# Values projected once per token, router logits as extra columns, x transposed a step earlier, q and k in three rounded products

## The edit

The values of a token are projected once, with 136 columns: `w_v` carries the router's weights as eight more, so the product also gives the logits of x. ScalarE then copies rows of it to the windows' places. `w_o` carries Wo @ router as eight more columns, so that the output projection gives the attention's part of the logits; VectorE adds the two and corrects for the mean, in place of the transposes `turn_x1` and the products `logits`. x of step i+3 is transposed and copied at the end of step i, not at turn 0 of step i+1. For steps 2 to 15, q and k are three fp32r products of rounded parts and rests; ScalarE rounds x (`xt_round`), GpSimd subtracts (`turned_low`). The two banks are one tile, so that a product of 136 columns lies in each half bank. Cut to its core:

```diff
-UNITS = [(0, 64), (128, 192), (256, 320), (384, 448), (32, 96), (288, 352), (160, 416)]
+UNITS = [(0, 64), (128, 192), (256, 320), (384, 448), (32, 96), (160, 416), (288, 352)]
...
+                def turned_low(k, par):                       # GpSimd
+                    pool.wait_ge(xt_high, k - 1)
+                    settle(pool)
+                    pool.tensor_tensor(xt_hl[:, 1, :], xt_sb[:, par, :], xt_hl[:, 0, :].bitcast(F32),
+                                       ALU.subtract).then_inc(xt_low, 1)
...
+                    if there(i + 3):                          # end of GpSimd's step
+                        turned_low(i + 3, 1 - par)
...
+                def xt_round(k, par):                         # ScalarE
+                    act.wait_ge(xt_ready, k + 1)
+                    after(act, qk_ps, 2 * k)
+                    settle(act)
+                    act.copy(xt_hl[:, 0, :], xt_sb[:, par, :]).then_inc(xt_high, 1)
...
+                def values_of(par, units, quarter, a, src, tiles, rows=32):
+                    dst = slice(32 * quarter, 32 * quarter + rows)
+                    return act.copy(v_sb[dst, par, units, :, a, 0:D],
+                                    quarter_ps[32 * src:32 * src + rows, tiles, 0:P].rearrange("p t (h d) -> p t h d", d=D))
...
+                def v_copy(k, par, part):
+                    if part == 0:
+                        act.wait_ge(v_ps, k + 1)
+                        after(act, pv_done, NU * (k - 1))
+                        act.copy(x_logit[:, k % 2, :, :], quarter_ps[:, :, DM:WIDE])
+                        for a in range(2):
+                            values_of(par, slice(0, TT), 2 * a, a, 2 * a, slice(0, TT), 64)
+                    elif part == 1:
+                        for quarter in range(2):
+                            values_of(par, slice(TT, NU), quarter, 0, quarter + 1, slice(0, 3))
+                    else:
+                        values_of(par, slice(4, 7, 2), 2, 1, 3, slice(0, 3, 2))
+                        values_of(par, slice(4, 7, 2), 3, 1, 0, slice(1, 4, 2))
+                        values_of(par, slice(5, 6), 2, 1, 1, slice(3, 4))
+                        values_of(par, slice(5, 6), 3, 1, 2, slice(3, 4)).then_inc(v_copied, 1)
...
-                        if u == 0 and there(i + 2):           # ScalarE's step, after the exponential of unit u
-                            xt_copy(i + 2, par)
...
-                        if u == 2 and there(i + 1):
-                            v_copy(i + 1, 1 - par, 0)
+                        if 2 <= u < 5 and there(i + 1):
+                            v_copy(i + 1, 1 - par, u - 2)
                         if u == 3 and there(i + 2):
                             scratch_free(act, i + 2)
                             store_half(act, i + 2, par, 1, range(2, C))
-                        if u == (2 if last else 3) and not first:
-                            x1_copy(i - 1, 1 - par)
...
-                    if there(i + 1):
-                        v_copy(i + 1, 1 - par, 1)
+                    if there(i + 3):
+                        xt_copy(i + 3, 1 - par)
+                        xt_round(i + 3, 1 - par)
...
-                    dve.tensor_tensor(res[:, :, :], bank[0][:, :].rearrange("p (t d) -> p t d", t=TT), xb_sb[:, par, :, :],
-                                      ALU.add).then_inc(res_done, 1)
+                    for ps, t0, t1 in residual_ps(k):
+                        dve.tensor_tensor(sum_logit[:, t0:t1, :], ps[:, :, DM:WIDE], x_logit[:, par, t0:t1, :], ALU.add)
+                        last = dve.tensor_tensor(res[:, t0:t1, :], ps[:, :, 0:DM], xb_sb[:, par, t0:t1, :], ALU.add)
+                    last.then_inc(res_done, 1)
...
+                    dve.tensor_tensor(mean_logit[:, :, :], mean_var[:, :, 0:1].to_broadcast([P, TT, E]),   # top_two
+                                      r_sums[:, 0:1, :].to_broadcast([P, TT, E]), ALU.mult)
+                    link(dve.tensor_tensor(sum_logit[:, :, :], sum_logit[:, :, :],
+                                           r_sums[:, 1:2, :].to_broadcast([P, TT, E]), ALU.add), k, 1)
+                    link(dve.tensor_tensor(logit[:, :, :], sum_logit[:, :, :], mean_logit[:, :, :], ALU.subtract), k, 2)
...
+                    if k >= 2:                                # project_qk
+                        pe.wait_ge(xt_low, k - 1)
+                        pe.wait_ge(wqk_low, 2)
+                        for n in range(2):
+                            pe.matmul(bank[n][:, :], w_hl[:, n, 0, :], xt_hl[:, 1, :], start=True, stop=False)
+                            pe.matmul(bank[n][:, :], w_hl[:, n, 1, :], xt_hl[:, 0, :], start=False, stop=False)
+                            pe.matmul(bank[n][:, :], w_hl[:, n, 0, :], xt_hl[:, 0, :], start=False, stop=True).then_inc(qk_ps, 1)
+                        return
...
+                def project_v(k, par):
+                    if k == STEPS - 1:
+                        pe.wait_ge(res_done, k - 1)
+                    else:
+                        pe.wait_ge(qk_copied, 2 * (k + 2))
+                    for t in range(TT):
+                        last = pe.matmul(quarter_ps[:, t, 0:WIDE], xt_sb[:, par, t * P:(t + 1) * P], w_v[:, :],
+                                         start=True, stop=True)
                     last.then_inc(v_ps, 1)
...
+                    for ps, t0, t1 in residual_ps(k):         # project_out
+                        for t in range(t0, t1):
+                            last = pe.matmul(ps[:, t - t0, :], ctxt_sb[:, t * P:(t + 1) * P], w_o[:, :], start=True, stop=True)
...
-                            if there(i + 2):                  # TensorE's step, u == 0
-                                turn_x(i + 2, par)
...
+                        if u == NU and there(i + 3):
+                            turn_x(i + 3, 1 - par)
...
                         if u == 2 and there(i + 1):
-                            project_v(i + 1, 1 - par, 0)
-                        if not first:
-                            if u == (2 if last else 3):
-                                turn_x1(i - 1, 1 - par)
-                            if u == (3 if last else 4):
-                                logits(i - 1)
+                            project_v(i + 1, 1 - par)
```

More of the change, by code:

```diff
@@ L23 @@
 E, HID = 8, 256
+WIDE = DM + E
 EPS = 1e-5
@@ L93, in sem @@
             return ctx.enter_context(nc.semaphore(name))
-        bank = [ctx.enter_context(nc.psum_tensor(f"bank{i}", [P, 512], F32)) for i in range(2)]
+        both = ctx.enter_context(nc.psum_tensor("both", [P, 2, 512], F32))
+        bank = [both[:, i, :] for i in range(2)]
+        quarter_ps = both[:, :, :].rearrange("p b (h c) -> p (b h) c", h=2)
         score_ps = ctx.enter_context(nc.psum_tensor("score_ps", [P, 2, 512], F32))
@@ L109, in build @@
         minus_half = sb("minus_half", [P, TT])
-        w_q, w_k, w_v, w_o = (sb(n, [P, P]) for n in ("w_q", "w_k", "w_v", "w_o"))
+        w_q, w_k = (sb(n, [P, P]) for n in ("w_q", "w_k"))
+        w_v, w_o = (sb(n, [P, WIDE]) for n in ("w_v", "w_o"))
+        b_oc = sb("b_oc", [P, 1])
+        r_sums = sb("r_sums", [P, 2, E])
         b_q, b_k, b_v, b_qs = (sb(n, [P, 1]) for n in ("b_q", "b_k", "b_v", "b_qs"))
@@ L525, in split, with weights_qk_low @@
                         pool.tensor_tensor(qk_hl[:, n, 1, :], qk_f[:, n, :], qk_hl[:, n, 0, :], ALU.subtract).then_inc(halves, 1)
+                def turned_low(k, par):
[3 more added lines that the diff above has]
+                                       ALU.subtract).then_inc(xt_low, 1)
+                def weights_qk_low():
+                    pool.wait_ge(wqk_high, 2)
+                    settle(pool)
+                    for n, w in enumerate((w_q, w_k)):
+                        pool.tensor_tensor(w_hl[:, n, 1, :], w[:, :], w_hl[:, n, 0, :].bitcast(F32),
+                                           ALU.subtract).then_inc(wqk_low, 1)
                 def deviation(k):
@@ L579, in step @@
                         make_fill()
+                    if first:
+                        weights_qk_low()
+                        turned_low(2, 0)
                     if i >= 3:
@@ L699, in qk_copy @@
                         act.activation(qk_f[:, n, :], bank[n][:, :], ACT.Identity, bias=b[:, :], scale=s).then_inc(qk_copied, 1)
[L701 to L710, removed]
@@ L730, in step @@
                                        ACT.Exp).then_inc(exp_done, 1)
-                        if u == 0 and there(i + 2):
-                            xt_copy(i + 2, par)
+                        if u == 0 and first:
+                            xt_copy(2, 0)
+                            for n, w in enumerate((w_q, w_k)):
+                                act.copy(w_hl[:, n, 0, :], w[:, :]).then_inc(wqk_high, 1)
+                            xt_round(2, 0)
                         if u == 1 and there(i + 2):
                             qk_copy(i + 2)
-                        if u == 2 and there(i + 1):
```

(67 more changed lines are left out.)

115 lines of the change are left out of this document (57 added, 58 removed).

## The computation

```python
q, k, v = (split_heads(x @ W + b) for W, b in ((Wq, bq), (Wk, bk), (Wv, bv)))     # 16 heads of 8
# 7 windows of 64 tokens, 32 apart, and the last 64 tokens once more
scores = einsum("bhnqd,bhnkd->bhnqk", q[idx], k[idx]) / sqrt(8) + pos_bias
ow = softmax(scores) @ v[idx]                   # summed per token, divided by its number of windows
x1 = layernorm(x + merged @ Wo + bo)
logits = x1 @ router_w.T                        # 8 experts, the best 2 per token
g = sigmoid(top2(logits)); g = g / g.sum()
out = layernorm(x1 + sum_e g_e * (silu(x1 @ w_gate[e]) * (x1 @ w_up[e])) @ w_down[e])
```

## Where the time went without the edit

| | before |
|---|---|
| time, median of 3 runs | 729.2 us (729.01 to 730.03) |
| profiled execution: its own time / its span | 731.08 us / 729.0 us |
| busy: TensorE, its weight loads | 618.0 us (85%), 489.7 us (67%) |
| busy: VectorE, GpSimd, ScalarE | 509.1 us, 436.7 us, 370.4 us |
| busy from 214 to 253 us (39 us): TensorE, VectorE, GpSimd, ScalarE | 37.92, 30.41, 24.21, 19.56 us |
| DMA, mean over the span | 142 GB/s |
| start of the q and k projection in two steps that follow one another | 215.43 us, 242.83 us |

### Its profile

One profiled execution on the slowest core, in us unless ns is written; L12 is line 12 of the kernel. 1 busy time (PEld: TensorE's weight loads), 2 busy tenths in 40 slices (PEclk: granted clock), 3 DMA queues, 4 the chain that ended last, 5 costly groups with the idle time before them and its releaser, 6 DMA issues.

```text
span 729.0 us, 33526 instructions
## 1 busy us (share of the span) xinstructions
PE 618.0 (85%) x13466; PEld 489.7 (67%) x13466; DVE 509.1 (70%) x1622; ACT 370.4 (51%) x544; POOL 436.7 (60%) x486
## 2 busy tenths in 40 slices
PE   3689999999999999999999999889999999994000
PEld 1356677666667667666767666689999999994000
DVE  6836787766687787787776777757886767663364
ACT  2144444434444544554544533466776777772075
POOL 7720444645556656655646655667777777777474
PEclk8789999989999999999999999999999999998555
DMA  6895436435455455445455440234335333331593
GB/s 162 235 290 148 127 112 179 133 98 173 115 153 160 134 153 170 131 148 169 127 151 160 135 139 28 66 107 117 108 109 160 105 112 105 106 90 51 198 402 117
DMA packets 83577, 103.56 MB, mean 142 GB/s; under 512 B 15488, under 2 KB 70144, under 8 KB 83424
## 3 DMA queue, kind: packets, MB, share of 16 engines
q1 hardware_dynamic: 67008, 70.20, 33.8%
q0 software_dynamic: 8640, 17.84, 7.6%
q10 hardware_dynamic: 7776, 13.37, 5.1%
HBM read 60.12 MB, written 40.79 MB: 138 GB/s over the span
## 4 chain that ended last, share of the span: by engine, by line
PE 56%; issue 9%; POOL 9%; DMA 9%; DVE 8%; SPq 6%; ACT 1%; ACTq 1%; DVEq 0%; POOLq 0%
DMA scratch<-qk_hl 4%; PE o_ps L1374 4%; PE scoret_ps L1334 4%; PE o_ps L1498 4%; PE ctx_ps L1388 4%; PE ctx_ps L1498 4%; PE o_ps L1368 3%; PE score_ps L1327 3%; DMA blocks<-scratch 3%; PE score_ps L1316 3%; PE bank L1243 3%; PE bank L1301 2%; POOL results L569 2%; SPq L287 2%; PE scoret_ps L1316 2%
## 5 line engine op out<-in xcount | busy, mean ns | idle before, releaser
L304 POOL DMA_INDIRECT slots<-rows_sb,slot_at x128 | 129.0, 1008 | 121.3 <-PE o_ps L1374 76.0
L853 DVE TENSOR_REDUCE neg_max<-score_ps 128x16 f32<-128x1024 f32 x109 | 132.7, 1218 | 68.9 <-PE score_ps L1316 67.3
L729 ACT ACTIVATE prob<-scoret_ps 128x1024 f32<-128x1024 f32 x109 | 111.6, 1024 | 108.9 <-PE scoret_ps L1316 107.1
L569 POOL DMA_INDIRECT results<-scaled_sb,result_at x142 | 136.4, 960 | 43.1 <-issue 37.6
L765 ACT CAST w_slot<-wgu_sb 128x1024 fp32r x71 | 74.6, 1051 | 0.2
L1374 PE MATMUL o_ps<-v_sb,prob 128*64 128x18 f32 x2048 | 70.9, 210 | 1.9 <-issue 1.6
L1374 PEld LDWEIGHTS o_ps<-v_sb,prob 128*64 128x64 f32 x2048 | 67.4, 139 | 2.4 <-issue 2.4
L1334 PE MATMUL scoret_ps<-bias_hl,fold 128*128 128x512 f16 x218 | 66.5, 387 | 0.2 <-issue 0.2
L708 ACT COPY v_sb<-bank 64x512 f32<-64x512 f32 (+1 forms) x64 | 36.0, 563 | 55.7 <-PE bank L1304 34.0
L1388 PE MATMUL ctx_ps<-diag,o_sb 128*64 128x64 f32 x896 | 51.1, 234 | 8.0 <-DVE o_sb L868 6.1
L1316 PEld LDWEIGHTS scoret_ps<-blocks,stack 64*64 64x64 f16 x1792 | 39.5, 109 | 21.8 <-issue 2.3
(11 more groups left out here) (188 smaller groups left out, 1498.4 us busy)
## 6 DMA issues: line engine op xcount, KB each, us to landing
stack<-scratch SPq DMA_DIRECT2D x32, 512.0 KB
blocks<-scratch SPq DMA_DIRECT2D x126, 128.0 KB
scratch<-qk_hl SPq DMA_DIRECT2D x92, 128.0 KB
xin<-slots SPq DMA_DIRECT2D x71, 130.0 KB, 2.2
blocks<-results ACTq DMA_DIRECT2D x16, 512.0 KB, 10.2
scratch<-qk_hl ACTq DMA_DIRECT2D x36, 128.0 KB
x_sb<-in_x SPq DMA_DIRECT2D x16, 256.0 KB, 4.3
out<-y_sb SPq DMA_DIRECT2D x16, 256.0 KB, 3.2
```

Source lines behind the costliest of these rows:

```text
L304: nc.gpsimd.indirect_dma_start(slots, bass.IndirectOffsetOnAxis(ap=slot_at[:, k % 2, n:n + 1], axis=0), rows_sb[:, k % 2, n // TT, n % TT, ...
L569: pool.indirect_dma_start(results, bass.IndirectOffsetOnAxis(ap=result_at[s % RBUF][:, t:t + 1], axis=0), scaled_sb[:, s % RBUF, t, :], No ...
L729: act.activation(prob[:, (par + u) % 2, :], turned_scores(i, u)[:, :, :].rearrange("p b c -> p (b c)"), ACT.Exp).then_inc(exp_done, 1)
L853: dve.tensor_reduce(neg_max[:, par, :, v, :], ps[:, :, :].rearrange("p b (h k) -> p b h k", k=W), AX_X, ALU.max, negate=True).then_inc(max ...
```

## Expected

The prediction took TensorE to bound the kernel in the middle of the run: 729 us, less about 31 us saved over 14 steps, plus 8 us of waits, gives 706 us, between 697 and 719.

## On the chip

Slower: a run takes 3.2% more time than it did.

The changed kernel takes 756.1 us (median of 10 executions) where the kernel before takes 728.7 us beside it. The ratio is 1.032, 95% interval 1.0275 to 1.037: it is slower, by about 24 us.

A forecast was written before the change was run, and what follows sets the result against it.

The forecast's parts named there:

- TensorE bounds the steps: Mid-run, TensorE's instructions follow one another nearly without gaps and the chain of waits runs through them: 27.4 us a step.
- 0.6 us of new waits: In each of 14 steps, part of the saving returns, as scores wait for blocks and ScalarE copies more pieces: 8 us.
- What TensorE saves: Per step, values, transposes of normalised rows and q/k projection save 1.9 us, some 2.2 with logits; about 31 us over 14.
- The strongest way to the other side: ScalarE's copies and GpSimd's subtraction delay exponentials and stores; TensorE waits over 2.5 us a step, near 735 us; slower: 0.05.

## Looking back

### Why the prediction was wrong

The prediction was 706 us, between 697 and 719: TensorE bounds the steps, loses 1.9 to 2.2 us of work in each, and gets 0.6 us of new waits. The measured ratio is 1.032, about 24 us slower.

**What TensorE saves was sized nearly right.** It was forecast at 1.9 to 2.2 us a step. From start to start q and k took 1.47 us for 1.82 us, the values 1.03 us for 2.00 us, and the work of a step at full clock fell from 26.3 to 24.55 us, by 1.8 us.

**The step that failed is that TensorE bounds the kernel, and with it the 0.6 us of waits.** In steps at full clock the gaps grew by 2.5 us (from 1.3 to 3.9 us), more than the work fell. That TensorE was 97% busy in the stretch looked at did not mean that its work set the length of the step: with 2.1 us of useless products put into each step of the kernel before, it took 1.6% longer: some 12 us (7 to 17) of the 29 us showed. VectorE was 78% busy there, and was left out of the sum.

**The main cause: VectorE is held up by GpSimd, and TensorE waits for its row maxima.** The new subtraction for x on GpSimd runs when VectorE copies the slots, and that copy of 128 x 8 numbers takes 1.46 us in the median where it took 0.17; with the subtraction left out and q and k in fp32 it took 0.17 us again. The normalisation of the rows now runs inside GpSimd's split of q and k: in the step looked at the split began 0.16 us before it, and 0.46 us after it in the kernel before. One of its operations takes 0.63 us in the median, not 0.35. In the steps looked at the two stalls come to 2.5 us (1.3 and 1.2), as much as TensorE's gaps grew; between 97 and 436 us it waited 22.1 us for row maxima before plain scores, in the kernel before not at all. The decisive pair has the same work on TensorE (26.6 and 26.8 us a step at full clock), 20 useless products among it to keep the clock up: with the stalls left in it took 1.0338 of the time of the kernel before, and with the copy made by a reduction and the normalisation in a form that isn't held (the factor of each row left out) 1.0061. The difference, about 20 us of 735 us (13 to 28 by the ends of the intervals), is most of the loss. The Trainium skill, page "SBUF — State Buffer", section "Who interferes with whom", says that VectorE and GpSimd share one pair of ports, an exclusive lock held for a whole instruction, that copies and tensor-scalar operations can take it, and that a reduction never does. The traces agree: the copy ended with GpSimd's subtraction, and the reduction in its place took 0.16 us in all 16 cases.

**TensorE's clock hides what is won there.** In the fall looked at, TensorE was idle for parts of 6 us, and then the granted clock was 0.50, that is 1.2 GHz, for some 10 us; steps with a clock below 1.00 took 30.5 us, not 28.4. Six of 13 steps of the changed kernel were below 1.00, one of 13 before. Of the 19 us that these steps lost, 9 us lie there, and 10 us in steps that got longer at full clock. So with the two stalls made short and nothing else, the time was still 1.0267: steps at full clock had come down to 27.4 us, but ten of 13 had a lower clock in the execution profiled (over the whole span 0.877, and 0.879 to 0.896 in three others). 2.1 us of useless products in each step then made that kernel 2% faster, 1.0061. In the changed kernel with its stalls the same products brought nothing (1.0338), perhaps since they fell partly beside the waits. The prediction had no word on the clock. The Trainium skill, page "TensorE: Matmul & The Clock Gate", section "What's actually happening", says that the engine's default state is the throttled one and that activity releases it; the falls after gaps agree with that.

**What was feared and was not it.** The strongest way to the other side named ScalarE's copies and GpSimd's subtraction as delays of the exponentials and the stores, with waits of over 2.5 us a step and a time near 735 us. The gaps at full clock did grow by 2.5 us, but on another path; its time came out some 17 us too low, and it had no term for the clock. TensorE waited for an exponential 0.2 us in the whole run. The subtraction did harm, but through VectorE. The late load of x was not it either: issued sooner, its waits went and the ratio was 1.034. And the three rounded products with their subtraction are not the whole of it: with q and k in fp32 the copy of the slots was short again, but the normalisation was still held, and the ratio was 1.040.

**What stays open.** Even with the two stalls short a step at full clock is 27.4 us (three steps), with 24.6 us of work. That is 0.2 us less than the 27.65 us of the kernel before, for 1.7 us less work, and the best ratio that any form of the changed kernel reached was 1.0061: no gain over the kernel before was measured. The trace puts the largest of these gaps, 10.7 us in 11 waits between 97 and 436 us, before the transposes of the row maxima, behind VectorE's choice of experts, and 7.1 us in 7 waits before scores whose blocks came over DRAM. That VectorE's own work sets the step there was argued from this, not tested. How much of the 20 us belongs to the copy and how much to the normalisation wasn't separated at a steady clock; the steps at full clock came down by 0.4 us with the first and by 0.6 us more with the second. The kernels with both stalls short leave out the factor of each row, so none of them does the whole work; and the copy behind the normalisation was held in its place (0.82 us in the median, not 0.43).

### What to carry to other kernels

Before work is taken off the busiest engine, ask what the next engine in the loop has left: add useless work to the first and see how much of it shows. When an operation moves to GpSimd or moves in time, look at which copies and tensor-scalar operations of VectorE will run beside it, and write the short ones as reductions or in another form that isn't held. And compare steps at the same granted clock, or a fix of a wait can look like nothing.

### What the runs showed of the hardware

That useless matmuls can make a kernel faster was not in the prediction: 20 products of 256 columns a step took the clock between 44 and 450 us from 0.89 to 0.98, and the ratio from 1.0267 to 1.0061. And the form of a VectorE operation decided whether GpSimd held it: an operation with a scalar took 0.63 us in the median and up to 1.33 us beside the split, and a subtraction with a running sum, without the factor, 0.34 us (0.347 at most), with 0.08 us more to read the sum.
